# The convolution of tiles 8 to 15 issued for four tiles at a time, with 512 columns per product

**Trace summary.** One profiled execution on the slowest core, in us unless ns is written; L12 is line 12 of the kernel. 1 busy time (PEld: TensorE's weight loads), 2 busy tenths in 40 slices (PEclk: granted clock), 3 DMA queues, 4 the chain that ended last, 5 costly groups with the idle time before them and its releaser, 6 DMA issues.

```text
span 123.7 us, 4314 instructions
## 1 busy us (share of the span) xinstructions
PE 114.1 (92%) x1759; PEld 77.5 (63%) x1759; DVE 75.9 (61%) x189; ACT 41.6 (34%) x81; POOL 70.5 (57%) x102
## 2 busy tenths in 40 slices
PE   4998959999898899999999999999999998799990
PEld 1254527673365675777668767787777684587880
DVE  6261678342887687098739837981987378176531
ACT  0414172054608722532264044407322622430210
POOL 6970047508775588318834880776188308965640
PEclk9999985559999999999999999999999999999999
DMA  1999999997799994829386650504223152022024
GB/s 32 226 221 330 218 233 213 193 210 175 165 225 228 206 195 126 225 103 244 107 234 188 155 174 4 170 30 150 91 84 109 66 170 77 7 85 75 19 102 148
DMA packets 11378, 18.60 MB, mean 150 GB/s; under 512 B 1624, under 2 KB 2776, under 8 KB 11360
## 3 DMA queue, kind: packets, MB, share of 16 engines
q1 hardware_dynamic: 10512, 17.84, 56.1%
q10 hardware_dynamic: 560, 0.44, 1.8%
q0 software_dynamic: 288, 0.06, 0.4%
HBM read 14.12 MB, written 4.19 MB: 148 GB/s over the span
## 4 chain that ended last, share of the span: by engine, by line
PE 29%; POOL 26%; issue 25%; DVE 7%; DMA 5%; ACT 2%; ACTq 2%; POOLq 1%; DVEq 0%
POOL x L875 9%; POOL z_lo L881 9%; PE ps L361 6%; POOL rounded L862 6%; DMA xs<-in_x_dram 5%; PE ps L404 3%; PE ps L338 3%; PE ps L396 3%; PE ps L407 3%; PE ps L389 2%; PE ps L313 1%; PE ps L381 1%; DVE mix L599 1%; PE ps L321 1%; POOL q_round L853 1%
## 5 line engine op out<-in xcount | busy, mean ns | idle before, releaser
L875 POOL TENSOR_TENSOR x<-xr,delta 128x512 f32<-128x512 f32 x16 | 18.7, 1166 | 26.6 <-DVE delta L636 25.9
L361 PE MATMUL ps<-xs,conv_st 32*32 32x256 f32 x1280 | 30.0, 407 | 0.8 <-DMA xs<-in_x_dram 0.5
L881 POOL TENSOR_TENSOR z_lo<-z,z_hi 128x512 fp32r<-128x512 f32 x16 | 20.5, 1278 | 4.8 <-ACT z_hi L771 3.8
L361 PEld LDWEIGHTS ps<-xs,conv_st 32*32 32x32 f32 x1280 | 16.9, 104 | 8.1 <-issue 1.6
L771 ACT ACTIVATE z_hi<-z 128x512 fp32r<-128x512 f32 x16 | 10.1, 631 | 32.5 <-DVE z L644 32.3
L606 DVE TENSOR_REDUCE row_max<-ysb 128x2 f32<-128x512 f32 x16 | 10.8, 678 | 15.8 <-ACT ysb L759 15.8
L396 PEld LDWEIGHTS ps<-mix,x 128*128 128x128 f32 x128 | 16.6, 191 | 2.8 <-POOL x L875 0.6
L404 PE MATMUL ps<-sign,z_hi 128*128 128x512 f32 x60 | 17.6, 415 | 0.4 <-ACT aggb_bc L752 0.4
L389 PE MATMUL ps<-wq,xq 128*128 128x512 f16 x64 | 16.6, 381 | 0.8 <-DVE delta L636 0.5
L396 PE MATMUL ps<-mix,x 128*128 128x128 f32 x128 | 17.1, 276 | 0.1
L862 POOL TENSOR_SCALAR rounded<-ysb,c_inv 128x256 f32<-128x256 f32 x32 | 14.7, 477 | 3.1 <-DVE c_inv L622 3.1
(11 more groups left out here) (108 smaller groups left out, 102.4 us busy)
## 6 DMA issues: line engine op xcount, KB each, us to landing
xs<-in_x_dram SPq DMA_DIRECT2D x31, 256.0 KB, 5.0
xr<-in_x_dram SPq DMA_DIRECT2D x16, 256.0 KB, 3.1
out_dram<-res SPq DMA_DIRECT2D x15, 256.0 KB, 2.0
q_raw<-in_L_ffn_weight_dram SPq DMA_DIRECT2D x4, 256.0 KB, 3.7
xs<-in_x_dram ACTq DMA_DIRECT2D x1, 256.0 KB, 6.3
sign_raw<-in_L_ffn_kernel_dram SPq DMA_DIRECT2D x1, 256.0 KB, 8.3
out_dram<-res SPq DMA_DIRECT2D x2, 128.0 KB, 1.7
w_sb<-in_L_cond_W_dram ACTq DMA_DIRECT2D x2, 64.0 KB, 5.0
```

The lines of the kernel that those rows point to most:

```text
L361: mm = pe.matmul(Y[r][C * j:C * (j + 1), HL * qs[0]:HL * (qs[-1] + 1)], conv_st[C * r:C * (r + 1), m].rearrange("k o p -> k (o p)"), xs[C ...
L875: nc.gpsimd.tensor_tensor(x1[:, t % NX1, :], xr[:, t % 4, :], delta[:, t % 2, :], ALU.add)\
L881: nc.gpsimd.tensor_tensor(z_lo[:, t % NH, :], z[:, t % 2, :], z_hi[:, t % NH, :].bitcast(F32), ALU.subtract)\
```

**Old kernel.**

| | before |
|---|---|
| time, median of 2 runs | 126.85 us (125.24 and 128.46) |
| profiled execution: time / span | 125.65 us / 123.7 us |
| PE busy | 114.1 us (92%) |
| DVE busy | 75.9 us (61%) |
| POOL busy | 70.5 us (57%) |
| ACT busy | 41.6 us (34%) |
| convolution L361, 1,280 records of 32x256 | 30.0 us of PE |

**Reference program.**

```python
out = conv1d(x, weight, K=9, groups=4, padding=4)      # 32 -> 32 channels
out = out + (c @ c_weight.T)[:, :, None] + bias
# rows of out and of ffn_weight quantised to int8 by their absolute maxima
x = x + float16((q(out) @ q(ffn_weight).T) * scales)
h = gelu(gelu(emb @ W0 + b0) @ W1 + b1)
att = softmax(h @ W2 + b2)                             # (64, 8)
agg_w = einsum('bk,koi->boi', att, weight)             # a 32x32 matrix per batch element
y = einsum('boi,bih->boh', agg_w, x) + (att @ bias_k)[:, :, None]
x = x + scale * (y @ (kernel * 2 - 1))                 # signs, fp32
```

**Change tried.** The convolution of tiles 8 to 11 is issued whole at step 8 and that of tiles 12 to 15 at step 12, each product with both halves q (512 columns) as its moving data; steps 10 and 14 have none. The count of finished pairs goes up by two at once. The requests for x, the evictions and the order of the other engines stay as they were.

```diff
@@ -368,7 +368,7 @@
                 conv_inputs(n, qs)
                 for m in range(MS):
                     mm = conv_step(n, qs, m)
-                mm.then_inc(conv_done, 1)
+                mm.then_inc(conv_done, len(qs))
@@ -485,8 +485,10 @@
             for t in range(4, NT + 5):
-                if t % 2 == 0 and t < NT:
+                if t in (4, 6):
                     conv(t // 4, [t // 2 % 2])
+                if t in (8, 12):
+                    conv(t // 4, [0, 1])
                 if t == 4:
                     spread_bias(1)
                     mix_tile(0)
```

**Effect.** The kernel now needs 1.6% more time.

| | before | changed |
|---|---|---|
| time, median | 126.04 us (124.82 to 128.46, 10 runs) | 127.74 us (126.68 to 131.19, 11 runs) |
| ratio, with 95% interval | 1 | 1.0159 (1.0112 to 1.0206) |
| profiled execution: time / span | 125.65 / 123.7 us | 127.05 / 125.2 us |
| PE busy | 114.1 us | 112.6 us |
| convolution L361, records and busy time | 1,280; 30.0 us | 960; 29.0 us |

What follows compares the result with a forecast made beforehand. The prediction took TensorE to set the pace, with VectorE next in pairs without a convolution. Net 2 x 0.9 - 1.7 - 1.1 = -1.0 us from the profiled 125.65 gave 124.6 us, range 122.0 to 127.3.

Steps and rivals of the forecast that it cites:

- the price of the four-tile convolution: TensorE, convolution of four tiles at 512 columns: 4.4 us instead of 7.0, with a streaming floor of ten rounds, 4.5 us.
- steps 8 and 12: Steps that receive the whole four-tile convolution: each was to grow by 0.9 us.
- Most of TensorE's saving: TensorE saves 2.6 us for each four tiles, 5.2 in all; most was not to stay on the path, VectorE running late.
- 9.7 us for steps 10 and 11: Pair of steps left without a convolution: about 9.7 us, 1.7 saved.
- Steps 14 and 15: Second pair left without a convolution, where the scales stand before delta: about 1.1 us saved.
- No wait for the convolution's input: Step 12, near 81 us: the last x tile, asked for at 66.8, lands 4.4 us later, so no load wait appears.
- The named way to slower: 512-column products cost in proportion to columns: 7 us for four tiles, steps 8 and 12 grow 3.5 each, near 130 us; slower 0.08.

**Why the prediction was wrong.**

The prediction said 124.6 us, about 1 us less than the profiled execution before; measured were 127.74 us against 126.04, 1.6% slower (interval 1.1% to 2.1%).

**The main cause of the slowdown.** The change takes the convolution away from the head of steps 10 and 14. VectorE is late there with the scales of the tiles that TensorE needs next; the convolution had hidden that lag, and without it the lag becomes waits of TensorE. A pair of steps without a convolution asks TensorE for 7.8 us (11.3 less the 3.5 of the convolution) but takes 9.83. With most of VectorE's scale instructions at steps 9 and 13 left out the changed kernel took 124.02 us instead of 127.74; the same left out of the kernel before moved it by nothing measurable (ratio 0.9964, 0.9919 to 1.0009). About 1.8 us of idle products put into each gap cost nothing (127.9 us). Against these waits the wider products save too little on TensorE: 1.2 us for each four tiles (5.78 us busy against two times 3.5).

**The step that failed: the price of the four-tile convolution.** A convolution runs in ten rounds, each of one record on all sixteen 32x32 places of the array. The prediction estimated that streaming 512 columns takes 0.45 us, so ten rounds at least 4.5; it took 4.4 as the price, even a little under its own floor, and so let steps 8 and 12 grow by 0.9 us each. The convolution took 5.72, and the pairs of steps that hold it grew by 2.16 and 2.15. That is 2.5 of the 3.0 us by which the sum for steps 8 to 15 was off. The floor was near: with half of the array's places left out, the loads of a round came every 0.45 us and ten rounds took 4.71. With all sixteen places in use a round averages 0.57, 0.12 above streaming, and the prediction put that share at nothing.

The trace before had held the same share: a convolution with 256 columns took 3.52 us, 0.35 a round, where streaming by the same estimate takes 0.225. Adding the 0.12 to 0.13 that is left to 0.45 would have given 5.7 to 5.8 us, an estimate from those rows, against the measured 5.72; that the two shares have one cause is not shown.

A rule of the Trainium skill bears on it ("TensorE: Matmul & The Clock Gate", "Part 3: Packing small matmuls — row/col tiling"): loads of weights are pulled ahead of running products from a window of 64 entries, when they go to other row groups of the array or to a background buffer. A pass over sixteen places, two rounds, is 32 loads and 32 products in the records. The trace agrees in that 32 loads ran within the first 0.23 us and only one in the next 0.69, while with eight places loads came every 0.45 us; no run isolates the window from other causes, so why sixteen places cost more stays open.

**The steps that held.** Most of TensorE's saving was said not to stay on the path, with 9.7 us for steps 10 and 11; they took 9.83. Steps 14 and 15 were to save 1.1 us and saved 0.78. No wait for the convolution's input was to appear at step 12, and none did. With 2.16 and 2.15 in place of the two 0.9, the same sum gives 2.16 + 2.15 - 1.7 - 1.1 = +1.5 us; the trace has 2.16 + 2.15 - 1.50 - 0.78 = +2.03.

**The named way to slower.** The prediction's rival was that products cost in proportion to their columns, 7 us for four tiles and near 130 us in all. (By its own terms, 125.65 + 7.0 - 1.7 - 1.1 is 129.9; with only the 1.7 coming back, as its sentence has it, the sum is 131.) It pointed to the right term and overshot it, 7 us against 5.72. The old 256-column products put at the new places, both pairs at once, took 133.63 us, and steps 10 and 11 again 9.83. Their convolutions took over 9 us because of stops inside them whose cause stays open, so that time is no clean measure of 7 us convolutions.

**What VectorE's lag is made of.** A large part is one instruction. At steps 9 and 13 the multiplication that makes c_scale (the quantisation scales, four values a partition) took 1.26 us and ended with GpSimd's subtraction of 512 columns that makes z_lo; at step 14, with GpSimd idle, it took 0.17. The kernel before had the same 1.26 us at step 9, hidden behind the convolution. With a reciprocal in its place (0.18 us) at steps 9 and 13 the changed kernel took 126.18 us, level with before (0.9996, 0.9949 to 1.0043). The Trainium skill has this rule under "SBUF — State Buffer", "Who interferes with whom": a tensor_scalar of VectorE can use the port pair that it shares with GpSimd, and whichever comes second is blocked for the whole instruction. The traces agree, 1.26 against 0.17 us. The prediction read that VectorE ran late, and did not ask why.

**What to carry to other kernels.**

A saving on the busiest engine that also moves its work is two changes: price the work, and ask at each place that loses it which other engine was catching up behind it. A floor from streaming is a bound, not a price: take the share of a round that streaming does not explain, here 0.12 us with sixteen places, from rows of many rounds, which the trace of the kernel before can already hold. When a short instruction in the chain takes over a microsecond beside another engine's long one, exchange that instruction first.

**What the runs showed of the hardware that was not expected.**

- A multiplication of four values a partition on VectorE took 1.26 us while GpSimd's 512-column subtraction ran, and 0.17 us without it; a reciprocal at the same place took 0.18 us.
- A run of 320 convolution records of 256 columns on TensorE stopped for up to 1.99 us with no releaser that the profile shows, and 128 records with as many loads stood between two stops, at both steps. A run of 160 records of 512 columns showed no such stop at the same place. The cause stays open.
- Half of the array's places took 4.78 us where all sixteen took 5.78, for half of the work.
